# An elementwise add moved from VectorE to an accumulating DMA in a kernel of two convolution layers

### Which function is being tuned?

```python
# layer 0: global convolution, 32 x 32 Fourier modes
g = _gn(x)                                        # group norm, 16 groups
x_ft = rfftn(g, axes=(-2, -1))
Wc = einsum('or,rijc->oijc', proj, coeff_real) + 1j * einsum('or,rijc->oijc', proj, coeff_imag)
out_ft[:, :, :32, :32] = einsum('bcij,oijc->boij', x_ft[:, :, :32, :32], Wc)
x = x + irfftn(out_ft, s=(512, 512), axes=(-2, -1))
# layer 1: 5 x 5 convolution with reflected borders, 32 -> 32 channels
g = _gn(x)
x = x + conv5x5(reflect_pad(g, 2), weight)        # written as an FFT product in the reference
```

### Which lines change?

The VectorE instruction `make_y1` goes. GpSimd issues one DMA per period, behind `make_z`, that reads m from the `y2` buffer and accumulates it onto the `y1` buffer, both in SBUF. `y1` has two buffers, `store_y1` waits for the DMA and stands behind two refills in SyncE's order, and `make_y2`, which overwrites m, waits for the DMA too. ScalarE writes the triple straight into the `y2` buffer, and `make_m` works there in place, so that the `triple` buffer goes, and `keep_triple` waits for the store of that `y2` buffer of two periods before, no longer for the `make_m` of the last period.

```diff
-            triple = sb("triple", [P, STRIPS * W])
-            y1 = sb("y1", [P, STRIPS, W])
+            y1 = sb("y1", [P, 2, STRIPS, W])
...
+            def stored_of(ch):
+                h = ch.um % 2
+                return ch.b * (64 * ((CHUNKS - h) // 2)) + ch.i * 64 + (64 * (ch.um // 2) + 64)
+
+            def added_of(ch):
+                return (ch.b * (CHUNKS // 2) + ch.i + (ch.um // 2 + 1)) * 16
...
                     def store_y1(v):
-                        sp.wait_ge(y1_done, count(v))
-                        store(y1, 1, v, last_y1 if short(v) else y1_stored)
+                        sp.wait_ge(y1_added[v.um % 2], added_of(v))
+                        store(y1[:, v.um % 2], 1, v, last_y1 if short(v) else y1_stored[v.um % 2])
...
                     def period(ch, with_rows, has_next):      # SyncE
                         v = before(ch)
-                        store_y1(v)
                         refill(ch, 9, has_next)
                         refill(ch, 10, has_next)
+                        store_y1(v)
                         store_y0(v)
...
+                    def add_m(v):                             # GpSimd
+                        pool.wait_ge(q_kept, count(v))
+                        pool.sem_inc(pool_waits, 1)
+                        pool.wait_ge(both_done, count(v))
+                        pool.sem_inc(pool_waits, 1)
+                        h = v.um % 2
+                        nc.gpsimd.dma_start(wide(v, y1[:, h]), wide(v, y2[:, h]), accum_op=ALU.add
+                                            ).then_inc(y1_added[h], 16)
...
                         make_z(ch)
+                        add_m(v)
                         if has_next or not short(ch):
                             pool.wait_ge(e_ready, nth(pair(ch, 5) or pair(ch, 4)) + 1)
                             make_r(u)
...
-                    def keep_triple(u, free):
+                    def keep_triple(u):                       # ScalarE
                         act.wait_ge(conv_done[R_], count(u))
-                        if free is not None:
-                            act.wait_ge(both_done, free)
-                        nc.scalar.activation(wide(u, triple[:]), wide(u, acc[u.um % 2][:]).rearrange("p s w -> p (s w)"),
+                        act.wait_ge(y2_stored[u.um % 2], stored_of(u))
+                        if u.um % 2:
+                            act.wait_ge(last_y1, u.b * 32 + 32)
+                        nc.scalar.activation(wide(u, y2[:, u.um % 2]).rearrange("p s w -> p (s w)"), wide(u, acc[u.um % 2][:]).rearrange("p s w -> p (s w)"),
...
                     def make_m(v):                            # VectorE
                         dve.wait_ge(conv_done[P_], count(v))
                         dve.wait_ge(triple_kept, count(v))
-                        h = v.um % 2
-                        dve.wait_ge(y2_stored[h], v.b * (64 * ((CHUNKS - h) // 2)) + v.i * 64 + (64 * (v.um // 2) + 64))
+                        y = wide(v, y2[:, v.um % 2]).rearrange("p s w -> p (s w)")
                         nc.vector.scalar_tensor_tensor(
-                            wide(v, y2[:, v.um % 2]).rearrange("p s w -> p (s w)"),
-                            wide(v, acc[v.um % 2][:]).rearrange("p s w -> p (s w)"), wide(v, unscale[:, 0:1]),
-                            wide(v, triple[:]), ALU.mult, ALU.add).then_inc(both_done, 1)
+                            y, wide(v, acc[v.um % 2][:]).rearrange("p s w -> p (s w)"), wide(v, unscale[:, 0:1]),
+                            y, ALU.mult, ALU.add).then_inc(both_done, 1)
-
-                    def make_y1(v):
-                        dve.wait_ge(both_done, count(v))
-                        dve.wait_ge(q_kept, count(v))
-                        nc.vector.tensor_tensor(wide(v, y1[:]), wide(v, y2[:, v.um % 2]), wide(v, y1[:]), ALU.add
-                                                ).then_inc(y1_done, 1)
 
                     def make_y2(v):
                         dve.wait_ge(conv_done[I_], count(v, LAST))
+                        dve.wait_ge(y1_added[v.um % 2], added_of(v))
...
                         low(ch, P_)
-                        make_y1(v)
```

More of the change, by code:

```diff
@@ L794, in two_conv_layers @@
             triple_kept, q_kept = sem("triple_kept"), sem("q_kept")
-            both_done, y0_done, y1_done, y2_done = sem("both_done"), sem("y0_done"), sem("y1_done"), sem("y2_done")
-            y0_stored, y1_stored = sem("y0_stored"), sem("y1_stored")
+            both_done, y0_done, y2_done = sem("both_done"), sem("y0_done"), sem("y2_done")
+            y1_added = [sem(f"y1_added{i}") for i in range(2)]
+            y0_stored = sem("y0_stored")
+            y1_stored = [sem(f"y1_stored{i}") for i in range(2)]
             last_y0, last_y1 = sem("last_y0"), sem("last_y1")
@@ L805, in two_conv_layers @@
             moved, edge_rows = sem("moved"), sem("edge_rows")
-            pe_waits, sp_waits = sem("pe_waits"), sem("sp_waits")
+            pe_waits, sp_waits, pool_waits = sem("pe_waits"), sem("sp_waits"), sem("pool_waits")
             SOURCE = ((0, 0, 0, 1.0), (0, 1, 1, -1.0), (1, 0, 1, 1.0), (1, 1, 0, 1.0))
@@ L994, in _ @@
                     sp.wait_ge(y0_stored, B * 64 * LAST + 64)
-                    sp.wait_ge(y1_stored, B * 64 * LAST)
                     for h in range(2):
+                        sp.wait_ge(y1_stored[h], B * 64 * ((CHUNKS - h) // 2) + 64)
                         sp.wait_ge(y2_stored[h], B * 64 * ((CHUNKS - h) // 2) + 64)
                     sp.wait_ge(last_y0, B * 32 + 32)
-                    sp.wait_ge(last_y1, B * 32)
+                    sp.wait_ge(last_y1, B * 32 + 32)
                 @block.gpsimd
@@ L1039, in _ @@
                     samples(pool, lambda b, par, has_next: periods(pool, b, par, has_next, period))
+                    add_m(Chunk(B - 1, 1, 0, LAST))
                 @block.tensor
@@ L1213, in keep_q @@
                         act.wait_ge(conv_done[Q_], count(u))
[L1214 to L1219, removed]
+                        act.wait_ge(y1_stored[u.um % 2], stored_of(u))
+                        if u.um % 2:
+                            act.wait_ge(last_y1, u.b * 32 + 32)
+                        nc.scalar.activation(wide(u, y1[:, u.um % 2]).rearrange("p s w -> p (s w)"),
                                              wide(u, acc[u.um % 2][:]).rearrange("p s w -> p (s w)"),
@@ L1245, in period @@
                             one_group(ch.b + 1, g, ch.um - 1)
-                        keep_triple(ch, count(v))
+                        keep_triple(ch)
                         keep_y0(v)
@@ L1283, in _ @@
                     high(first, P_, None)
-                    keep_triple(first, None)
+                    keep_triple(first)
                     high(first, Z_, None)
@@ L1447, in _ @@
                     dve.sem_inc(y2_done, 1)
-                    dve.sem_inc(last_y0, 32)
-                    for s in (y0_stored, *y2_stored):
+                    for s in (last_y0, last_y1):
+                        dve.sem_inc(s, 32)
+                    for s in (y0_stored, *y1_stored, *y2_stored):
                         dve.sem_inc(s, 64)
```

### What does the profiler show before the change?

How to read it: one execution, slowest core, us unless ns; L and a number is a source line. 1 busy time by engine, 2 the same in 40 slices (tenths; PEclk the granted TensorE clock), 3 DMA queues, 4 the chain that set the end, 5 groups by cost and what they waited for, 6 DMA issues and landing times.

```text
span 4607.1 us, 155634 instructions
## 1 busy us (share of the span) xinstructions
PE 4244.4 (92%) x60178; PEld 2318.3 (50%) x60178; DVE 4349.1 (94%) x4218; ACT 2127.9 (46%) x3574; POOL 1240.6 (27%) x534
## 2 busy tenths in 40 slices
PE   8999996389999999999999999999999999999998
PEld 3444444235555555455555554555555555555555
DVE  8999996789999999999999999999999999999998
ACT  1222221245555555555555545554555555555454
POOL 0000000033333333333333333333333333333332
PEclk9999995589999999999999999999999999999999
DMA  9899893246656665666566655665666656666665
GB/s 409 361 395 382 359 396 108 79 106 148 155 141 152 149 155 142 151 149 154 142 151 152 151 144 148 152 151 144 151 151 150 148 146 156 149 157 150 152 153 122
DMA packets 372648, 830.51 MB, mean 180 GB/s; under 512 B 70144, under 2 KB 71424, under 8 KB 339328
## 3 DMA queue, kind: packets, MB, share of 16 engines
q1 hardware_dynamic: 372352, 826.53, 63.4%
HBM read 554.66 MB, written 271.58 MB: 179 GB/s over the span
## 4 chain that ended last, share of the span: by engine, by line
DVE 30%; issue 16%; SPq 14%; POOL 7%; DMA 5%; PE 4%; ACT 3%; DVEq 0%; ACTq 0%; POOLq 0%
DVE e_ring L1363 10%; SPq L915 9%; POOL point L1004 7%; DVE x_ring L1348 7%; DMA x_ring<-x 5%; SPq L932 5%; DVE split L1377 4%; DVE y L1394 4%; PE acc L1055 3%; ACT split L1201 2%; DVE point L1368 2%; DVE y L1386 1%; DVE y_src L1308 1%; DVE y L1400 1%; PE area L1070 0%
## 5 line engine op out<-in xcount | busy, mean ns | idle before, releaser
L1055 PE MATMUL acc<-split,taps 64*64 64x512 f16 x43104 | 2595.8, 378 | 109.3 <-DVE y L1386 71.0
L1055 PEld LDWEIGHTS acc<-split,taps 64*64 64x64 f16 x43104 | 1444.6, 107 | 1174.0 <-issue 345.9
L1377 DVE SCALAR_TENSOR_TENSOR split<-point,cur,split 128x1032 f16<-128x1032 f32 (+1 forms) x872 | 1278.0, 1470 | 86.4 <-ACT split L1201 85.0
L1004 POOL TENSOR_TENSOR point<-e_ring 128x1032 f32<-128x1032 f32 (+1 forms) x352 | 826.6, 2349 | 1569.1 <-DVE split L1377 1560.0
L1201 ACT ACTIVATE split<-point,cur 128x1032 f16<-128x1032 f32 (+1 forms) x872 | 984.7, 1135 | 20.6 <-POOL point L1004 14.0
L1004 POOL TENSOR_TENSOR point<-x_ring 128x1032 f32<-128x1032 f32 (+1 forms) x176 | 412.7, 2345 | 1036.5 <-DVE e_ring L1363 838.6
L295 DVE BATCH_NORM_STATS2 bn<-x_pair 128x6 f32<-128x512 f32 x1024 | 620.0, 679 | 55.0 <-DMA x_pair<-x 26.5
L1348 DVE SCALAR_TENSOR_TENSOR x_ring<-area,cur,x_ring 128x1024 f32<-128x1024 f32 x520 | 648.5, 1272 | 13.0 <-PE area L1070 6.5
L1363 DVE SCALAR_TENSOR_TENSOR e_ring<-x_ring 128x2064 f32<-128x2064 f32 (+2 forms) x353 | 632.8, 1793 | 0.0
L1070 PE MATMUL area<-cols,staged 64*128 64x512 f32 x2080 | 546.3, 627 | 68.5 <-ACT staged L1186 64.4
L1194 ACT COPY x_ring<-x_ring 128x4 f32<-128x4 f32 x520 | 102.5, 197 | 1085.9 <-DVE x_ring L1348 1085.9
(11 more groups left out here) (134 smaller groups left out, 2121.1 us busy)
## 6 DMA issues: line engine op xcount, KB each, us to landing
x_ring<-x SPq DMA_DIRECT2D x2056, 128.0 KB, 2.7
x_pair<-x SPq DMA_DIRECT2D x128, 2048.0 KB, 13.5
result<-y SPq DMA_DIRECT2D x2048, 128.0 KB, 2.4
coeff_raw<-coeff_re SPq DMA_DIRECT2D x32, 128.0 KB, 2.8
coeff_raw<-coeff_im SPq DMA_DIRECT2D x32, 128.0 KB, 3.0
x_ring<-x SPq DMA_DIRECT2D x48, 64.0 KB, 2.4
modes_store<-modes_y SPq DMA_DIRECT2D x1, 2048.0 KB, 6.3
y_modes<-modes_store SPq DMA_DIRECT2D x8, 256.0 KB, 2.8
```

Source lines behind the costliest of these rows:

```text
L1004: nc.gpsimd.tensor_tensor(point_of(ch, k), a, b, ALU.subtract).then_inc(pt_ready[k], 1)
L1055: last = nc.tensor.matmul(bank[2 * C * c:2 * C * (c + 1), s], lhs, split[rows, k, g_part, c, a:a + W], start=first and a == 0 and n == 0, ...
L1377: nc.vector.scalar_tensor_tensor(half(ch, k, 1), point_of(ch, k), cur[:, ch.par, GAIN:GAIN + 1], half(ch, k, 0), ALU.mult, ALU.subtract).t ...
```

### How long did it take before?

| what | value |
|---|---|
| median of three runs (4593.94 to 4622.11) | 4619.22 us |
| profiled execution | 4608.92 us |
| its span in the trace | 4607.1 us |
| busy over the span: PE / DVE / ACT / POOL | 92% / 94% / 46% / 27% |
| DMA queue of SyncE, share of 16 engines | 63.4% |
| one period of the second pass (start of one `make_y1` to the next, 2499.47 to 2520.31 us) | 20.84 us |

### Did it help?

New time over old: 1.088, so slower.

The changed kernel takes 5016.32 us (4997.44 to 5033.82, four runs) beside 4612.23 us for the kernel before on the same chip. The ratio is 1.088, with a 95% interval of 1.082 to 1.0941: slower by 8.8%. The profiled execution took 4997.44 us, its span is 4995.6 us, 388.5 us more than before.

What follows compares the result with a forecast made beforehand. VectorE was taken to set the 20.8 us period, with TensorE right behind; without the add, TensorE would hold it near 20.3 us. The sum was 4619 - 88 + 10 = 4541 us, range 4500 to 4700 us.

Steps and rivals of the forecast that it cites:

- ScalarE and SyncE have room for what moves there: In the second pass, the work moved onto ScalarE and SyncE was taken to fit, with no time charged for it.
- The way to the other side that was named: Accumulating transfer or its issue takes some 11 us, stopping VectorE, then TensorE: 4707 to 4795 us; slower had chance 0.25.
- the bound of 9.6 us: Pessimistic landing time for the 512 KB transfer, four times a 128 KB store's 2.4 us; 9 to 10 us remained.
- 88 less 10: Second pass: 0.5 us saved in each of 176 periods is 88 us, less 10 us for late transfers or loads.
- TensorE's floor: Second-pass period held up by TensorE's 20.2 us of work and about 0.1 us of gaps, so near 20.3 us.
- the 10 us for late transfers and loads: Taken off the gain for periods in which the accumulating transfer doesn't fit or loads come late.

### Why was the prediction wrong?

The prediction was 4541 us within 4500 to 4700 us, with 0.60 for faster and 0.25 for slower; the kernel took 5016.32 us, a ratio of 1.088.

**The main cause.** Two side parts of the change meet, and neither costs much alone. First, the triple is written into the y2 buffer that the chunk's `make_m` used to claim only a period later: in the kernel before, one chunk's triple was written at 2518.00 us and its `make_m` ran at 2537.47 us. Here it stands with SyncE's stores (the first four of the eight are y2's):

```profile
2516.66 8.13 SPq L932 DMA_DIRECT2D result<-y  x8
...
2518.00 1.20 ACT L1208 ACTIVATE triple<-acc,cur,unscale 128x1024 f32<-128x1024 f32 x1 [0.31 <-DVE y L1386]
...
2537.47 1.28 DVE L1386 SCALAR_TENSOR_TENSOR y<-acc,unscale,triple 128x1024 f32<-128x1024 f32 x1
```

With two y2 buffers, the buffer that the triple now wants is the one whose final store SyncE is only then issuing. Secondly, y1's stores moved behind the refills, ahead of y0's and y2's, so y2's stores come four issues later. In every second period ScalarE then stood some 8 us, at most 11.1 us, before the triple, and TensorE 3.9 us at the median, at most 7.2 us, before product Q. Of TensorE's idle time ahead of the products, 418.5 us (109.3 us before), 364.7 us ended with the triple.

The times that show it: with the separate triple buffer put back, and nothing else undone, 4493.91 us (0.9752 of before); with y1's stores moved to the end of SyncE's period, and nothing else undone, 4560.88 us (0.9917); with the triple in the y2 buffer alone in the kernel before, 4623.51 us (1.0038); with the accumulating DMA taken out, VectorE's add back and both parts kept, 4949.9 us (1.0765). Not quite free is the triple's place beside the transfer, 4560.88 us against 4493.91; what y1's stores cost in their new place with a separate triple buffer is contained in 4493.91 us and wasn't measured by itself. What the changed kernel loses over that last one, 1.088 against 1.0765, is all that can be laid on the transfer and what hangs on it in this order; it wasn't taken apart further.

**Why a small shift costs so much.** In the kernel before with the triple alone moved, ScalarE waited 4.16 us in one period of the trace and TensorE 0.94 us, since TensorE had product Z to do. That margin is used up by some 4 us. Of the 8 us in the changed kernel the rest falls on TensorE, and the loss runs round a loop that spans two periods: 24 issues of SyncE in a row (18.5 to 19.9 us), y2's store, the triple, TensorE's products, VectorE, GpSimd, and SyncE again. Four such loops took 45.6 to 48.2 us, in place of 41.7 us for two periods.

**The step that failed** is the clause "ScalarE and SyncE have room for what moves there". ScalarE has room in busy time, 46% of the span, but what moved to the two engines were a buffer's deadline and a place in an order. The prediction put the price of both at nothing and never asked when the triple's new buffer comes free; they cost what lies between 4493.91 us, with the separate triple buffer, and 5016.32 us. Two readings of the trace of before would have shown it: y2's stores were issued from 2516.66 us on, and the triple was written at 2518.00 us, before they could land.

**The way to the other side that was named** was the accumulating transfer: 11 us or more, with `make_y2` stopping for it. It didn't happen. The transfer landed in 4.9 us (4.5 to 7.1) in the changed kernel, GpSimd's issue took 0.86 us, and the bound of 9.6 us was about twice the landing. The Trainium skill, DMA: Bandwidth & Descriptors, section on the anatomy of one DMA issued by GpSimd, fits one DMA as 2.0 us plus the bytes at 436 GB/s. As an estimate from that page, 512 KB would take 3.2 us; the measured 4.9 us, accumulating and with 66% of the DMA engines' time taken, is 1.7 us more. The chance of 0.25 for slower was thus given for a path that the kernel did not take.

**What was right in mechanism**: VectorE set the pace, TensorE stood right behind it, and moving the add away is worth time. With the separate triple put back, the change gains 2.5%, 109 us (4603.38 to 4493.91), where the sum had 88 less 10, so 78 us. The mis-sized term is TensorE's floor, 20.2 us busy and 0.1 us of gaps, so 20.3 us a period; whether anything of the 10 us for late transfers and loads came true can't be told from the total. In that run the period is 20.12 us on average over the pass, where it was 20.75 us before, and in three periods in a row TensorE was busy throughout at 19.87 us each. The first line below is two periods of the kernel before, from the first matmul of product Z on, the second those three:

```profile
2497.32:2538.90 41.58, 40.29 (x641) 22.62 (x642) 40.62 (x31) 22.57 (x39) 14.32 (x7) 1.00 0.61 151
2487.76:2547.37 59.61, 59.61 (x962) 29.83 (x960) 57.51 (x43) 33.55 (x57) 23.93 (x13) 1.00 0.75 182
```

A period has 320 matmuls in both: 5 x 60 for the products, 12 for layer 0's rows and 8 for the row modes (a stretch also counts those that its edges cut). They filled 20.14 us before and 19.87 us in the new run, at a granted clock of 1.00 in both. So the busy time of before was no floor: 0.27 us a period of it went, and the gaps with it, once TensorE was fed without a break. Why the busy time shrank wasn't taken apart.

**What the clock added.** TensorE's busy time grew by 136.6 us (4244.4 to 4381.0) with the same 60178 matmuls, and its idle time by the remaining 251.9 of the 388.5 us. Granted clock behind two stops of the changed kernel, three stretches behind the longest, of 7.2 us, and one behind a usual one, of 3.9 us (busy us of PE first, the clock before the DMA share):

```profile
2521.90:2524.40 2.50, 2.47 (x24) 1.27 (x28) 0.45 (x1) 2.50 (x7) 0.00 (x0) 0.50 0.69 204
2524.40:2527.00 2.60, 2.60 (x28) 1.27 (x24) 2.60 (x3) 0.95 (x1) 0.00 (x0) 0.50 0.71 187
2527.00:2531.00 4.00, 4.00 (x76) 2.24 (x68) 0.60 (x1) 1.11 (x1) 2.39 (x1) 0.96 0.74 161
...
2614.25:2619.25 5.00, 5.00 (x48) 2.51 (x52) 2.97 (x3) 3.42 (x7) 0.00 (x0) 0.50 0.70 208
```

After 7.2 us of idleness TensorE ran 5.1 us at a clock of 0.50, the lower level of 1.2 GHz: 24 matmuls in 2.47 us, against 76 in 4.00 us once it was back near 2.4 GHz. Behind the stop of 3.9 us it ran 5.0 us at 0.50 as well. Where the stops are gone, in the kernel with the separate triple, it was busy 4234.5 us in all. So about a third of the loss (136.6 of 388.5 us) is longer busy time for the same matmuls, behind the stops and not in them.

### What carries over to other kernels?

Before a result is written straight into a later stage's buffer, compare two times in the trace of before: when the new writer wants it, and when the last reader of its old content, above all a store, has landed; a saved buffer can bring that wait forward by a whole period. On an engine that issues all DMAs in order, each place is a deadline for everything behind it: ask which buffer each store frees and who waits for that, and put stores that nobody waits for into gaps where the engine waits anyway. When a change bundles a real saving with such side parts, take the parts back one at a time: here the saving was real, 2.5%, and two side parts together turned it into a loss of 8.8%.

### What did the runs show of the hardware?

- An accumulating transfer of 512 KB within SBUF, issued by GpSimd, landed in 4.9 us in the changed kernel, where the DMA engines are 0.66 busy, and in 5.5 us in the faster one with the separate triple, where they are 0.74 busy, as medians. GpSimd was held 0.86 us by it.
- Issue time on SyncE took a large part of the loop, though a store of 128 KB landed in 2.4 us as before: 24 issues in a row took 18.5 to 19.9 us of its 45.6 to 48.2 us. The Trainium skill, DMA: Bandwidth & Descriptors, section on issuing engines not being separate queues, calls the time on the sequencer "usually small relative to the DMA itself"; here a store's issue has a median of 0.58 us against 2.4 us to landing, so less for one, but 12 stores and 12 loads a period stand in one line.
- A stop of TensorE of 7.2 us was followed by 5.1 us at a granted clock of 0.50, and one of 3.9 us by 5.0 us at 0.50. Behind the first, a matmul took twice as long (24 in 2.47 us) as it did once the clock was back at 0.96 (76 in 4.00 us).
